# Attention start of a four-stage kernel: further PSUM banks for the first batch, x loaded first, throwaway transposes, score units twelve ahead

**Trace summary.** How to read it: one execution, slowest core, us unless ns; L and a number is a source line. 1 busy time by engine, 2 the same in 40 slices (tenths; PEclk the granted TensorE clock), 3 DMA queues, 4 the chain that set the end, 5 groups by cost and what they waited for, 6 DMA issues and landing times. The chain is left out here.

```text
span 1030.9 us, 17430 instructions
## 1 busy us (share of the span) xinstructions
PE 866.9 (84%) x6510; PEld 697.0 (68%) x6510; DVE 629.0 (61%) x1540; ACT 443.8 (43%) x971; POOL 243.1 (24%) x319
## 2 busy tenths in 40 slices
PE   3589869878989978999965888988897698899995
PEld 2344434534544467999954777888897698889995
DVE  2558867766777456545468576666666543654555
ACT  1236846755667724424314253353353232343331
POOL 1202631571398102513201000000000000233230
PEclk9769999989989999999967899999999899999998
DMA  8700370292078335258152000000000000943715
GB/s 255 239 1 1 132 260 1 76 341 102 2 275 300 156 134 212 73 185 302 50 192 114 1 2 1 1 0 0 0 1 1 1 2 1 394 158 129 269 60 175
DMA packets 46493, 118.49 MB, mean 115 GB/s; under 512 B 5892, under 2 KB 28572, under 8 KB 42064
## 3 DMA queue, kind: packets, MB, share of 16 engines
q1 hardware_dynamic: 43344, 109.44, 29.6%
q0 software_dynamic: 3072, 8.03, 2.2%
HBM read 69.96 MB, written 47.87 MB: 114 GB/s over the span
## 5 line engine op out<-in xcount | busy, mean ns | idle before, releaser
L696 DVE TENSOR_REDUCE attn_nm<-banks 128x2 f32<-128x1024 f32 x128 | 155.2, 1219 | 51.5 <-PE banks L884 51.3
L540 ACT ACTIVATE attn_pt<-banks 128x512 f32<-128x512 f32 x256 | 139.7, 598 | 42.6 <-PE banks L904 39.8
L904 PE MATMUL banks<-attn_qp,attn_kp 64*128 64x512 f32 x256 | 105.4, 475 | 13.5 <-ACT attn_qp L522 11.0
L884 PE MATMUL banks<-attn_kp,attn_qp 64*128 64x512 f32 x256 | 93.4, 486 | 9.3 <-DVE attn_nm L696 5.6
L1204 ACT ACTIVATE moe_sil<-banks 128x256 f32<-128x256 f32 (+1 forms) x96 | 36.6, 382 | 131.5 <-PE banks L67 130.8
L65 PE MATMUL banks<-ssm_ft_hi,ssm_w_hi 128*128 128x256 f32 x256 | 77.0, 301 | 17.7 <-DVE ssm_work L1896 17.4
L919 PE MATMUL banks<-attn_pt,attn_v 128*32 128x256 f32 x1024 | 82.9, 399 | 1.9 <-ACT attn_ot L529 1.8
L904 PEld LDWEIGHTS banks<-attn_qp,attn_kp 64*128 64x128 f32 x256 | 43.8, 192 | 54.8 <-ACT attn_pt L540 25.6
L1214 DVE TENSOR_TENSOR moe_hid<-moe_sil,banks 128x256 f32<-128x256 f32 (+1 forms) x96 | 40.0, 418 | 62.1 <-ACT moe_sil L1204 61.4
L1985 POOL TENSOR_TENSOR ssm_rq<-ssm_ms,proj_nhalf 128x4 f32<-128x4 f32 x8 | 11.7, 1459 | 268.7 <-DVE ssm_ms L2266 268.7
L66 PE MATMUL banks<-ssm_ft_lo,ssm_w_hi 128*128 128x256 f32 x256 | 73.4, 287 | 0.0
(11 more groups left out here) (332 smaller groups left out, 2558.6 us busy)
## 6 DMA issues: line engine op xcount, KB each, us to landing
moe_expert_hi<-split_experts SPq DMA_DIRECT2D x14, 704.0 KB, 6.9
moe_expert_lo<-split_experts SPq DMA_DIRECT2D x14, 704.0 KB, 8.3
attn_raw<-in_wexp SPq DMA_DIRECT2D x18, 544.0 KB, 4.7
split_experts<-split_first_hi SPq DMA_DIRECT2D x5, 1088.0 KB, 6.8
split_experts<-split_first_lo SPq DMA_DIRECT2D x5, 1088.0 KB, 8.9
moe_expert_hi<-split_experts SPq DMA_DIRECT2D x14, 384.0 KB, 8.1
moe_expert_lo<-split_experts SPq DMA_DIRECT2D x14, 384.0 KB, 9.4
split_experts<-split_second_hi SPq DMA_DIRECT2D x4, 1088.0 KB, 6.9
```

The source lines that it names most:

```text
L540: act.activation(pt[:, T % 3, a, :], ps_sc[:, a % 2, :], ACT.Exp, scale=HD ** -0.5).then_inc(exp_done, 1)
L696: dve.tensor_reduce(nm[:, qt, 2 * i:2 * i + 2], ps_ring[:, ring.slot(name), :, :], AX_X, ALU.max, negate=True).then_inc(emptied["dve"], 1)
L884: ins = pe.matmul(o[:, half, :], qp[rows, i, at:at + P], kp[rows, i // 2, :], start=True, stop=True)
L904: pe.matmul(ps_sc[:, a % 2, :], kp[rows, g, P * kt:P * (kt + 1)], qp[rows, 2 * g + a // 2, :], start=True, stop=True).then_inc(sc_filled, 1)
```

**Old kernel.**

| what | value |
|---|---|
| median of 3 runs | 1035.41 us (1033.59 to 1035.71) |
| the profiled execution | 1032.71 us, span of its trace 1030.9 us |
| busy share: TensorE, VectorE, ScalarE, GpSimd | 84%, 61%, 43%, 24% |
| row maxima of the score units, L696 | x128, 1219 ns each |
| exponentials, L540 | x256, 598 ns each |
| granted TensorE clock, 84 to 92 us | 1.00 |
| granted TensorE clock, 60 to 76 us | 0.71 |
| TensorE busy, 84 to 92 us | 7.31 of 8 us |
| first instructions of the stage after attention | 375.01 us |

**Task.**

```python
h = layernorm(x)
q = (h @ wq).reshape(bs, S, 16, 16); k, v = ...        # 16 query heads, 8 key and value heads, 16 wide
q = _apply_rope(q, cos, sin); k = _apply_rope(k, cos, sin)
scores = jnp.einsum('bhsd,bhtd->bhst', q, k_e) * inv_sqrt_d
probs = softmax(scores); out = probs @ v_e
x = x + out.reshape(bs, S, 256) @ wo
```

**Modification.** The first batch's load of x becomes the first DMA of the kernel, ahead of the barrier that opens the attention stage. TensorE makes 36 throwaway transposes before it transposes x, 14 before the projections and 20 after them. The first batch's projections alternate between `ps_m` and `ps_pv`, and its packs (all but the first query pack) go through `ps_sc`, so that the ring holds score units alone. In the steps, units run twelve ahead of the scores in place of ten; requeries come one step earlier (steps 2, 6, 10 and 14 in place of 3, 7, 11 and 15), outputs and the output projection one step later, and the next batch's last two projections, keys and first queries one step earlier.

```diff
 # build
+                sp.dma_start(X[:, 0:TB, :], a["x"][0].rearrange("(t p) d -> p t d", p=P)).then_inc(first_loaded, 16)
                 sp.dma_start(ident[:, :], a["ident"]).then_inc(loaded, 16)
 # attention_stage: SyncE
-                sp.dma_start(X[:, 0:TB, :], x_dram[0].rearrange("(t p) d -> p t d", p=P)).then_inc(x_loaded[0], 16)
 # units_at
-                    ns = [(0, 8 + 3 * s + i) for i in range(3)]
-                elif 10 + 2 * s < 4 * UNIT:
-                    ns = [(b, 10 + 2 * s), (b, 11 + 2 * s)]
-                elif s >= 11 and b + 1 < B:
-                    ns = [(b + 1, 2 * (s - 11)), (b + 1, 2 * (s - 11) + 1)]
+                    ns = [(0, 8 + 4 * s + i) for i in range(4)]
+                elif 12 + 2 * s < 4 * UNIT:
+                    ns = [(b, 12 + 2 * s), (b, 13 + 2 * s)]
+                elif s >= 10 and b + 1 < B:
+                    ns = [(b + 1, 2 * (s - 10)), (b + 1, 2 * (s - 10) + 1)]
 # slots of the ring, first batch
-        for name, n in (("k0", 0), ("q0", 0), (None, 0), ("q1", 0), (None, 2), ("k1", 0), (None, 4), ("q2", 0), (None, 6),
-                        ("q3", 0)):
...
+        ring.add("q0_0", "act")
+        for n in range(UNIT):
+            ring.add(f"u0_{n}", "dve")
+        FIRST_PACKS = ("k0", "q1", "k1", "q2", "q3")
 # TensorE
                 def project(r, t):
-                    misc.wait_free(pe, m_emptied, f"qkv{r}_{t}")
+                    o = ps_pv if r == 0 and t % 2 == 1 else ps_m
+                    if r > 0:
+                        misc.wait_free(pe, m_emptied, f"qkv{r}_{t}")
+                    elif t >= 2:
+                        pe.wait_ge(rotated, 2 * (t - 1))
...
                 def pack(r, name):
-                    o = begin(f"{name}_{r}")
+                    first = r == 0 and name in FIRST_PACKS
+                    if not first:
+                        o = begin(f"{name}_{r}")
+                    else:
+                        o = ps_sc
+                        if name != "k0":
+                            pe.wait_ge(first_emptied, FIRST_PACKS.index(name))
...
                 pe.wait_ge(const_loaded, const_loads)
+                throwaway(36)
                 turn(0)
                 pe.wait_ge(w_split, 1)
+                throwaway(14)
                 for t in range(TB):
                     project(0, t)
+                throwaway(20)
                 pe.wait_ge(ones_set, 2)
 # TensorE, a step (ScalarE and VectorE follow)
-                    if s == 3 and b < B:
-                        requery(b, 1, 0)
+                    if s in (2, 6, 10) and b < B:
+                        requery(b, (s + 2) // 4, 0)
...
-                    if s == 15 and r is not None:
+                    if s == 14 and r is not None:
                         requery(r, 0, 0)
```

More of the change, by code:

```diff
@@ L178, in attention_stage @@
 def attention_stage(nc, x_dram, wqkv, wo, rope, X, ident, banks, xd, ys, zero_rows, zeroed, const_loaded, const_loads,
-                    expert_weights, projections, norms_dram, split_experts, split_proj, staging):
+                    expert_weights, projections, norms_dram, split_experts, split_proj, staging, first_loaded):
     with ExitStack() as ctx:
@@ L218, in attention_stage @@
         w_loaded, wo_loaded, c_loaded = sem("w_loaded"), sem("wo_loaded"), sem("c_loaded")
-        x_loaded = [sem(f"x_loaded{b}") for b in range(B)]
+        x_loaded = [first_loaded] + [sem(f"x_loaded{b}") for b in range(1, B)]
         set_up, ones_set, w_act, w_split, nhalf_set = (
@@ L223, in attention_stage @@
         filled, m_filled = sem("filled"), sem("m_filled")
+        first_filled, first_emptied = sem("first_filled"), sem("first_emptied")
         emptied = {"dve": sem("emptied_dve"), "act": sem("emptied_act")}
@@ L307, in attention_stage @@
                         ring.add(f"k0_{r}", "act")
+                    if s == 9 and r is not None:
+                        ring.add(f"q0_{r}", "act")
                 if i == 2:
@@ L310, in attention_stage @@
                 ring.add(f"u{ub}_{n}", "dve")
-            if not us and s == 8 and r is not None:
-                assert False
             if s == 0 and r is not None:
@@ L316, in attention_stage @@
                 ring.add(f"q3_{b}", "act")
-            if s == 9 and r is not None:
-                ring.add(f"q0_{r}", "act")
             if s == 10 and r is not None:
@@ L327, in attention_stage @@
                     misc.add(f"qkv{r}_{half}", "rot")
-                if s == 2 and half == 0 and b > 0:
+                if s in (2, 6, 10) and b < B:
+                    misc.add(f"retr{b}_{(s + 2) // 4}{'ab'[half]}", "act")
+                if s == (3 if b < B else 2) and half == 0 and b > 0:
                     misc.add(f"ot{GROUPS * b - 1}", "dve")
-                if s == 3 and b < B:
-                    misc.add(f"retr{b}_1{'ab'[half]}", "act")
-                if s == (4 if b < B else 3) and half == 1 and b > 0:
+                if s == 4 and r is not None:
+                    misc.add(f"qkv{r}_{2 + half}", "rot")
+                if s == (5 if b < B else 3) and half == 1 and b > 0:
                     misc.add(f"at{b - 1}_1", "dve")
[L334 to L342, removed]
+                if s in (7, 11, 15) and half == 0 and b < B:
+                    misc.add(f"ot{GROUPS * b + (s - 7) // 4}", "dve")
+                if s == 9 and 0 < b < B:
                     misc.add(f"wo{b - 1}_{half}", "dve")
@@ L346, in attention_stage, with wait_packed @@
                     ring.add(f"wo{b - 1}_1", "dve")
[L347 to L352, removed]
-                if s == 15 and r is not None:
-                    misc.add(f"retr{r}_0{'ab'[half]}", "act")
+                if s == 12 and half == 0 and b < B:
+                    misc.add(f"at{b}_0", "dve")
+                if s == 14 and r is not None:
+                    misc.add(f"retr{r}_0{'ab'[half]}", "act")
+        def wait_packed(eng, r, name):
+            if r == 0 and name in FIRST_PACKS:
+                eng.wait_ge(first_emptied, FIRST_PACKS.index(name) + 1)
+            else:
+                ring.wait_emptied(eng, emptied, f"{name}_{r}")
         def staging_of(j):
@@ L498, in values @@
                     act.wait_ge(m_filled, misc.filled(f"qkv{r}_{t}"))
+                    src = ps_pv if r == 0 and t % 2 == 1 else ps_m
                     if r >= 2 and t == 0:
                         act.wait_ge(pv_done, STEPS * (r - 1))
-                    act.activation(v[:, r % 2, t, :, 0:HD], ps_m[:, QC + KC:].rearrange("p (j d) -> p j d", d=HD),
+                    act.activation(v[:, r % 2, t, :, 0:HD], src[:, QC + KC:].rearrange("p (j d) -> p j d", d=HD),
                                    ACT.Copy).then_inc(v_copied, 1)
@@ L513, in pack @@
                 def pack(r, name):
-                    act.wait_ge(filled, ring.filled(f"{name}_{r}"))
                     n = 2 * int(name[1])
                     dst = (kp if name[0] == "k" else qp)[:, n:n + 2, :]
+                    if r == 0 and name in FIRST_PACKS:
+                        act.wait_ge(first_filled, FIRST_PACKS.index(name) + 1)
+                        act.activation(dst, ps_sc[:, :, :], ACT.Copy).then_inc(first_emptied, 1)
+                        return
+                    act.wait_ge(filled, ring.filled(f"{name}_{r}"))
                     act.activation(dst, ps_ring[:, ring.slot(f"{name}_{r}"), :, :], ACT.Copy).then_inc(emptied["act"], 1)
@@ L571, in step @@
                         values(r, 0)
-                    if s == 3 and b < B:
-                        requery(b, 1, 0)
+                    if s in (2, 6, 10) and b < B:
+                        requery(b, (s + 2) // 4, 0)
+                    if s == 4 and r is not None:
+                        values(r, 2)
+                    if s == 8 and r is not None:
+                        pack(r, "k0")
+                        query_copies(r, 0, HEADS_A)
+                    if s == 9 and r is not None:
+                        pack(r, "q0")
                     if s == 12 and b < B:
                         attended(b, 0)
[L576 to L585, removed]
                     if s == 13 and r is not None:
                         query_copies(r, 1, HEADS_B)
-                    if s == 15 and r is not None:
+                    if s == 14 and r is not None:
                         requery(r, 0, 0)
@@ L601, in step @@
                         copy_out(GROUPS * b - 1)
+                    if s in (2, 6, 10) and b < B:
+                        requery(b, (s + 2) // 4, 1)
                     if s == 2 and 0 < b < B:
                         pack(b, "q3")
[L604 to L610, removed]
+                    if s in (2, 3, 5, 6) and r is not None:
+                        key_copy(r, (2, 3, 5, 6).index(s))
+                    if s == 4 and r is not None:
+                        values(r, 3)
+                    if s == (5 if b < B else 3) and b > 0:
                         attended(b - 1, 1)
```

(109 more changed lines are left out.)

**Outcome.** Change in run time: -2.9%.

| | before | after |
|---|---|---|
| median of 4 runs | 1034.5 us (1032.05 to 1035.71) | 1002.6 us (998.52 to 1006.05) |
| the profiled execution, its span | 1032.71 us, 1030.9 us | 1006.05 us, 1004.2 us |
| first score of the first step | 63.03 us | 46.92 us |
| first score to end of the last exponential | 301.7 us | 286.1 us |
| first instruction of the stage after attention | 375.01 us | 343.18 us |

The ratio is 0.9705 with a 95% interval of 0.9653 to 0.9756: the kernel is 32 us faster. Attention ends 31.8 us sooner. Half of that is there at the first score (16.1 us), the other half comes in the 64 steps (15.6 us). What follows attention has the same code; it took 5 us longer in the profiled execution after, one of the two longer of its four runs.

The account below looks back on a forecast made before the run. Until the first score one chain (load, projections, rotations, packs, units, requery) bounds the kernel, later a nearly always busy TensorE, VectorE close behind. 15.5 us at the start, 3 clock, 3 requeries: 1035.4 - 21.5 = 1014 us, range 1007 to 1022.

Parts of the forecast that it names:

- the 64 steps: Attention steps after the first score: 3 us from a busier TensorE's clock, 3 us from requeries one step earlier.
- The direction: Whole kernel: faster, chance 0.95; within 0.2%, 0.03; slower, 0.02.
- the start: First batch's chain from load to first score: first score at 47.5 us in place of 63.03, 15.5 us sooner.
- The step that failed: Attention steps: requeries one step earlier take scores' waits for copies, 9.6 us, off the path; 3 us credited.
- to the first projection: Start of attention: x issued first, 36 throwaways before its transposes; first projection at 16.5 us in place of 18.24.
- to the first key pack: First projection to first key pack: with two banks GpSimd paces it, 11 us instead of 18.7.
- to the first unit: First key pack to first score unit: 7.0 us falls to 5.5 at the high clock.
- to the first score: Eight units and the requery: with packs elsewhere, maxima, row scaling and a warm requery take 14.5 us, from 19.1.
- The clock: First attention steps, clock 0.71 before: a TensorE kept busy saves 3 us more there.
- the sum: Whole kernel: 1035.4 us less 21.5 us of gains gives 1014 us.
- After attention: Everything after the attention stage starts sooner and is otherwise equal.

Follow-up runs that it names:

- the four experiments: First batch's part alone, 1016.21 us; new step order alone, 1016.35; changed kernel with requeries and outputs at old steps, 1020.84; changed kernel without throwaway transposes, 1000.54.

**Why the prediction was wrong.**

The prediction was 1014 us, between 1007 and 1022; the kernel took 1002.6. Of the 21.5 us that it forecast, 15.5 were for the preparation of the first batch and 6 for the 64 steps; the profiled executions give 16.1 and 15.6. The direction and the start were right, the steps were undervalued.

**The step that failed.** It said that requeries one step earlier take 9.6 us of waits off the path, and credited 3 us, "since the exponentials stand close behind". That credit was mis-sized. With requeries and outputs alone put back to their old steps, the kernel took 1020.84 us, and its steps 303.1 us in place of 286.1, about as long as before the change (301.7). The late copies stand at the first step of each group of four, and there the kernel lost 15.6 us over 15 places, 1.1 us each with few exceptions. The copy, made by ScalarE itself, stood between two exponentials. ScalarE stopped for 1.46 us (0.27 us for the transposes, 0.60 the copy, 0.59 for the score that needs the copy) where the changed kernel pauses 0.26. TensorE's trace shows only 0.69 us of this as its own wait. The kernel before shows the same pauses (0.27, 0.60 and 0.59 us). The exponentials were not a second limit behind the wait but the other half of the same loop: score, exponential, score.

This is the main cause of the gain in the steps, so far as the runs show: put back, it takes the whole gain of the steps away. With the earlier start of the first batch it makes the result. With the first batch's part alone the kernel took 1016.21 us (before: 1035.1), with the new order of the steps alone 1016.35 us. The clock is not the main cause: with the new order alone they were 12.0 us shorter than before (289.7 us), though they had 25.9 us at a clock of 0.50 where the kernel before had 27.3.

**The start was right.** The first score was forecast at 47.5 us and came at 46.92. Term by term:

| stretch | before | forecast | measured | without throwaways |
|---|---|---|---|---|
| to the first projection | 18.24 | 16.5 | 15.81 | 15.06 |
| to the first key pack | 18.7 | 11 | 10.4 | 12.4 |
| to the first unit | 7.0 | 5.5 | 6.3 | 7.2 |
| to the first score | 19.1 | 14.5 | 14.5 | 14.5 |

The misses have both signs, so that part of the close hit is luck. The 5.5 us to the first unit were forecast at the high clock; the clock was at 0.50 from 27.7 to 37.9 us, and it took 6.3. A second bank for the projections lets GpSimd pace the tiles, and taking packs out of the ring leaves VectorE's maxima. The last of the four stretches owes a part to the clock: pairs of units started 4.02 us apart before, at a clock of 0.50; in the changed kernel they start 3.05 us apart at that clock and 2.41 us apart once it has risen. No run has the old banks at the high clock. The last column of the table shows what the throwaways are worth: 2.1 us of the first score, and nothing in the whole (1000.54 us without them).

**The clock.** The prediction credited 3 us for a warmer TensorE in the first steps. From the first score to the end of step 2 the stretches at 0.50 fell only from 10.2 to 6.8 us, which can give back at most 1.7 us. The steps themselves became slower there: from the end of step 0 to that of step 2 it took 18.15 us in place of 14.45, for steps 0 and 1 now hold four units each in place of three, and a requery lies in step 2 in place of step 3. With requeries and outputs put back it took 16.41 us. This is work moved ahead, and whether later steps return all of it the runs do not show. Over all steps TensorE was at 0.50 for 17.1 us in place of 27.3, by an estimate from this at most 5 us of its work, half the difference. Before, one of the falls came where TensorE stood waiting for spare rows at the turn of a batch; rows of the timeline and of the stretch behind it, kernel before:

```profile
215.05 0.64 PE L919 MATMUL banks<-attn_pt,attn_v 128*32 128x256 f32 x8
219.07 1.11 PE L836 MATMUL banks<-all_ident,attn_st 128*128 128x128 f32 x4 [3.38 <-DVE attn_st L705]
```

```profile
218.20:228.40 10.20, 8.64 (x42) 4.66 (x44) 4.36 (x5) 3.51 (x7) 8.75 (x14) 0.50 0.82 295
```

TensorE stood still for 3.4 us, the clock fell to 0.50 (the 1.2 GHz level) and stayed there for 10.2 us. The Trainium skill's page "TensorE: Matmul & The Clock Gate", Part 1, says that the gate sets the clock by how busy TensorE has been of late; this fall agrees. How often it falls differs between executions of like code, so these 5 us are not shown to belong to the change.

**What the sum left out.** The requeries' wait for spare rows and low parts at the turn of a batch (9.7 us before, 1.0 after) was not in the sum. By itself it does not explain the surplus: with units twelve ahead and requeries late that wait is gone too, and the steps are no shorter. The steps around the turn (15 and 0) are then 8.3 us shorter than before, and the others lose 9.7, as waits for exponentials, weighted values and maxima grow. In the changed kernel both gains are there, and the runs do not divide the 15.6 us between them. No kernel was run with early requeries and units ten ahead: there the units that the requery needs come in its own step.

**After attention** nothing was forecast but the shift, and the runs bear it out in the main: 655.9 us before, 661.1 after, and 654.8 to 657.2 us in the kernels of the four experiments. The 5 us of the profiled execution after stay unexplained; the code there is the same.

**What to carry to other kernels.**

- Where two engines hand work to each other through two buffers, price a wait in that loop on both: how long does the partner go without its next piece, from the end of its last to the start of its next. Here 0.69 us of idle TensorE was 1.1 us of nearly every group of four steps. The Trainium skill's page "Perfetto Trace Analysis", Optimization Strategy, advises to look for gaps on the most contended engine and for what ends them; that finds this wait, and its length there gives only part of the price.
- A longer lead is worth what it allows to be moved. Twelve units ahead with requeries at their old steps gained nothing; with the requeries (and the outputs) moved as well, so that the copy is made a step before it is needed, the steps were 17 us shorter.
- Before paying for warm-up work, run the kernel without it: 70 throwaway transposes brought the first score 2.1 us nearer and the end no nearer.

**What the runs showed of the hardware that was not expected.**

The throwaways did not keep the clock up. They ended at 24.3 us, TensorE then waited 1.93 us for GpSimd and 2.17 us for VectorE around one pack, and the clock fell all the same:

```profile
27.70:37.90 10.20, 7.37 (x30) 5.33 (x31) 7.58 (x26) 4.25 (x11) 1.02 (x1) 0.50 1.10 320
```

TensorE was busy for 7.37 of these 10.2 us, and the clock stayed at 0.50 throughout. Without any throwaways it stood at 0.50 from 26.4 us for 13.7 us. A warm engine at the start of a chain full of waits is not warm at its end.
